# Attention rows as two fp32r parts in two row tiles, with causal masks by matmul and maxima over two banks

**Profile.** One profiled execution on the slowest core, in us unless ns is written; L12 is line 12 of the kernel. 1 busy time (PEld: TensorE's weight loads), 2 busy tenths in 40 slices (PEclk: granted clock), 3 DMA queues, 4 the chain that ended last, 5 costly groups with the idle time before them and its releaser, 6 DMA issues.

```text
span 783.8 us, 13017 instructions
## 1 busy us (share of the span) xinstructions
PE 742.0 (95%) x4024; PEld 496.8 (63%) x4024; DVE 480.4 (61%) x1144; ACT 365.1 (47%) x717; POOL 40.4 (5%) x73
## 2 busy tenths in 40 slices
PE   4999999999999787999998899999899999999998
PEld 3788887888888641343433344343388788888886
DVE  6643366445678889888877688881177543453443
ACT  4433334334076800576666567678824433333331
POOL 4000010000222020000000000000011000000000
PEclk9999999999999995899999899999999999999999
DMA  6223622322012587606426072501002223223241
GB/s 248 82 80 109 252 81 82 120 80 80 1 54 81 162 203 110 99 17 101 78 37 112 6 110 45 72 1 45 0 2 81 81 80 119 82 82 119 81 134 54
DMA packets 36287, 67.89 MB, mean 87 GB/s; under 512 B 12443, under 2 KB 26611, under 8 KB 34419
## 3 DMA queue, kind: packets, MB, share of 16 engines
q1 hardware_dynamic: 36232, 67.19, 32.4%
HBM read 55.84 MB, written 8.59 MB: 82 GB/s over the span
## 4 chain that ended last, share of the span: by engine, by line
PE 76%; DMA 9%; DVE 7%; SPq 4%; issue 2%; ACT 1%; POOL 1%; DVEq 0%
PE bank L527 18%; PE bank L528 18%; PE bank L529 18%; PE bank L697 7%; PE bank L685 7%; DMA rows<-bias_k 6%; PE bank L655 6%; SPq L433 3%; DVE maxp L1145 2%; PE bank L687 1%; DVE masked L1151 1%; DMA qk_scr<-parts 1%; DVE qk L1080 1%; DVE qk_stat L1084 1%; DMA raw<-w_ffn 1%
## 5 line engine op out<-in xcount | busy, mean ns | idle before, releaser
L924 ACT ACTIVATE probs<-bank 128x512 f32<-128x512 f32 (+3 forms) x384 | 166.5, 496 | 118.3 <-PE bank L687 85.3
L655 PE MATMUL bank<-rows 108*128 108x512 bf16 (+3 forms) x384 | 129.3, 352 | 21.2 <-DMA rows<-bias_k 9.7
L527 PE MATMUL bank<-xnT_hi,gu_hi 128*128 128x512 f32 x352 | 139.8, 397 | 2.4 <-DVE xnT_lo L977 2.1
L528 PE MATMUL bank<-xnT_lo,gu_hi 128*128 128x512 f32 x352 | 139.4, 396 | 0.0
L529 PE MATMUL bank<-xnT_hi,gu_lo 128*128 128x512 f32 x352 | 139.2, 396 | 0.0
L1151 DVE CUSTOM_DVE_ANT_0 masked<-bank,masks 128x128 f32<-128x128 f32 (+3 forms) x256 | 119.8, 486 | 31.0 <-PE bank L655 27.7
L685 PE MATMUL bank<-rows 111*128 111x512 bf16 (+3 forms) x384 | 121.4, 336 | 1.9 <-DMA rows<-max_scr 0.9
L1018 DVE TENSOR_TENSOR hid<-bank,silu 128x512 f32<-128x512 f32 x44 | 30.4, 692 | 102.0 <-PE bank L529 96.5
L1145 DVE TENSOR_REDUCE maxp<-bank 128x1 f32<-128x512 f32 x128 | 86.6, 686 | 6.6 <-PE bank L655 5.2
L839 ACT ACTIVATE hid_hi<-hid 128x512 fp32r<-128x512 f32 x44 | 27.8, 632 | 129.0 <-DVE hid L1018 129.0
L685 PEld LDWEIGHTS bank<-rows 111*128 111x128 bf16 x384 | 37.2, 98 | 76.0 <-ACT probs L924 57.3
(11 more groups left out here) (88 smaller groups left out, 870.8 us busy)
## 6 DMA issues: line engine op xcount, KB each, us to landing
raw<-w_ffn SPq DMA_DIRECT2D x44, 768.0 KB, 4.3
rows<-qk_scr SPq DMA_DIRECT2D x51, 128.0 KB
qk_scr<-parts SPq DMA_DIRECT2D x4, 1536.0 KB, 7.1
raw_qkv<-w_qkv SPq DMA_DIRECT2D x1, 3072.0 KB, 11.2
rows<-qk_scr SPq DMA_DIRECT2D x7, 384.0 KB
v_quad<-v_aug SPq DMA_DIRECT2D x8, 336.0 KB, 10.4
x_tok<-x SPq DMA_DIRECT2D x8, 256.0 KB, 5.4
y<-x_tok SPq DMA_DIRECT2D x8, 256.0 KB, 3.6
```

Source lines behind the costliest of these rows:

```text
L527: pe.matmul(dst, a_hi, b_hi, start=start, stop=False)
L528: pe.matmul(dst, a_hi, b_lo, start=False, stop=False)
L655: ins = pe.matmul(ps[:, 0:width], q_rows[0:ROW_MAX, next_slot, h, t * P:(t + 1) * P], k_rows[0:ROW_MAX, next_slot, h, j * HALF:j * HALF + ...
L924: act.activation(probs[:, u % 3, h, 0:width], bank_b(s, u, h)[0][:, 0:width], ACT.Exp).then_inc(probs_done, 1)
```

**Starting point.**

| what | value |
|---|---|
| profiled execution | span 783.8 us |
| TensorE (PE) busy | 742.0 us, 95% |
| VectorE (DVE) busy | 480.4 us, 61% |
| ScalarE (ACT) busy | 365.1 us, 47% |
| score matmuls for the maxima, L655 | x384, 129.3 us |
| final score matmuls, L685 | x384, 121.4 us |
| mask matmuls, L687 | x256, 55.3 us |
| values matmuls, L697 | x768, 82.4 us |
| one weight load of 128x128, bf16 (L685) | 98 ns |
| one weight load of 128x128, fp32r (L527) | 188 ns |
| output copy oT, L908, 128x512 | 597 ns |
| chain that ended last | PE 76%, DMA 9%, DVE 7% |

**Computes.**

```python
qkv = jnp.einsum('bsd,ed->bse', hidden_states, w_qkv)
qkv = jnp.clip(qkv, -CLIP_QKV, CLIP_QKV)
q, k, v = jnp.split(qkv, 3, axis=-1)
q = _layer_norm(q, q_ln_w, q_ln_b)
k = _layer_norm(k, k_ln_w, k_ln_b)
...
scores = jnp.einsum('bqhd,bkhd->bhqk', q, k) * scale
rel = pos[None, :] - pos[:, None]
bias = slopes[:, None, None] * rel.astype(jnp.float32)
scores = jnp.where(rel <= 0, scores + bias, -jnp.inf)
probs = jax.nn.softmax(scores, axis=-1)
attn = jnp.einsum('bhqk,bkhd->bqhd', probs, v).reshape(B, S, D)
return jnp.einsum('bsd,ed->bse', attn, w_out)
```

**Modification.** q and k are split into two fp32r parts instead of three bf16 parts; three products of 16 rows each, four bias rows and two maximum rows make 52 or 54 rows, which fit in 64 partitions. Heads of even and odd number lie in the lower and the upper half of the partitions, so a head pair is computed by two matmuls in two row tiles of 64, each into a bank of its own. The causal mask on the maximum side becomes a bf16 matmul over all 128 rows, and VectorE takes the maxima of two banks (a head pair, or two) in one plain reduce. Ring A has two places of two banks; the values accumulate in one bank instead of two. One ScalarE pass and one VectorE pass per token tile of the splitting fall away; the scratch holds four-byte elements, and the bias rows are copied to DRAM scratch first. Token halves of the first quad are loaded whole, without the separate early load of the queries.

```diff
-PARTS = 3
+PARTS = 2
-Q_RUNS = ((0, 3), (0, 2), (0, 1))
-K_RUNS = ((0, 1), (0, 1), (0, 1), (1, 1), (1, 1), (2, 1))
-N_PAIRS = 6
+Q_RUNS = ((0, 2), (0, 1))
+K_RUNS = ((0, 1), (0, 2))
+N_PAIRS = 3
 ROW_BIAS = N_PAIRS * HD
-N_BIAS = 4 * PARTS
+N_BIAS = 2 * PARTS
+RG = P // 2
...
+def chunk(t, half):
+    diag = t // HT == half
+    return t, half, (t % HT + 1) * P if diag else HALF, diag
+def pairs_of(t, half):
+    return [(((t, half),), (j,)) for j in range(2)]
+EARLY_UNITS = [(((0, 0),), (0, 1)), (((1, 0),), (0, 1))] + pairs_of(2, 0) + pairs_of(3, 0)
+WIDE_UNITS = [u for t in range(HT, NT) for u in pairs_of(t, 0)]
+LATE_UNITS = [(((5, 1),), (0, 1))] + pairs_of(6, 1) + pairs_of(7, 1)
...
+UNITS = [(((0, 0), (4, 1)), (0, 1))] + [u for i in range(len(WIDE_UNITS)) for u in WIDE_UNITS[i:i + 1] + ZIP_UNITS[i:i + 1]]
+assert len(UNITS) == 19 and len(FIRST_UNITS) == 20
...
-        ring_a, ring_b, o_ps = bank[0:3], bank[3:6], bank[6:8]
+        ring_b, o_ps = bank[4:7], bank[7]
...
-        def bank_a(s, parity, k):
+        def unit_a(s, k):
             if isinstance(s, int) and s >= NQ - 1:
-                return last_a, 1
-            return ring_a[(parity + k) % RING], RING
+                return 0, 1
+            return k % 2, 2
...
+            def max_unit(r, unit, slot):
+                chunks, js = unit
+                blocks = [(c, j) for c in chunks for j in js]
+                for i, (c, j) in enumerate(blocks):
+                    t, half, width, diag = chunk(*c)
+                    for a in range(2):
+                        own = slice(a * RG, a * RG + ROW_MAX)
+                        ins = pe.matmul(ring_ps[:, 2 * r + a, i * width:(i + 1) * width],
+                                        rows[own, slot, 0, j, t * P:(t + 1) * P],
+                                        rows[own, slot, 1, j, half * HALF:half * HALF + width],
+                                        start=True, stop=not diag)
+                    for a in range(2 if diag else 0):
+                        ins = pe.matmul(ring_ps[:, 2 * r + a, (i + 1) * width - P:(i + 1) * width],
+                                        steps[:, 0, :], mask[:, 0, :], start=False, stop=True)
+                return ins
...
-                    ins = pe.matmul(ps[:, 0:width], q_rows[0:ROW_MAX, next_slot, h, t * P:(t + 1) * P],
-                                    k_rows[0:ROW_MAX, next_slot, h, j * HALF:j * HALF + width], start=True, stop=True)
+                    ins = max_unit(r, what, next_slot)
...
-                args = (ps[:, 0:width], k_rows[0:N_ROWS, slot, h, kt * P:(kt + 1) * P],
-                        q_rows[0:N_ROWS, slot, h, q0:q0 + width])
-                ins = pe.matmul(*args, start=True, stop=not diag)
+                own, j = slice(h % 2 * RG, h % 2 * RG + N_ROWS), h // 2
+                ins = pe.matmul(ps[:, 0:width], rows[own, slot, 1, j, kt * P:(kt + 1) * P],
+                                rows[own, slot, 0, j, q0:q0 + width], start=True, stop=not diag)
                 if diag:
-                    ins = pe.matmul(ps[:, 0:P], ident_b[:, :], mask[:, :], start=False, stop=True)
+                    ins = pe.matmul(ps[:, 0:P], mask[:, 0, :], steps[:, 0, :], start=False, stop=True)
...
                 if kt == 0:
-                    atleast(pe, oT_done, s * 2 + (b - 1 + 2 * (u // NG)))
+                    atleast(pe, oT_done, s * 2 + (b + 2 * (u // NG)))
...
-                    if diag is None:
-                        dve.reduce_max(maxp[:, h, c:c + 1], ps[:, 0:width], AX_X).then_inc(ring_a_used, 1)
-                    else:
...
-                        dve.tensor_tensor_reduce(masked[:, (parity + k) % RING, 0:width], ps[:, 0:width],
-                                                 masks[:, HALF - width:HALF], 1.0, MASKED, ALU.add, ALU.max,
-                                                 maxp[:, h, c:c + 1]).then_inc(ring_a_used, 1)
+                    reduce_unit(ring_ps[:, 2 * r:2 * r + 2, :], what)
...
+            def reduce_unit(ps, unit):
+                chunks, js = unit
+                t, half, width, diag = chunk(*chunks[0])
+                if len(chunks) == 2:
+                    u, other, width, diag = chunk(*chunks[1])
+                    first, last = 2 * t + half, 2 * u + other
+                    dst = maxp[:, :, :, :, :].rearrange("p a t e j -> p a (t e) j")[:, :, first:last + 1:last - first, :]
+                    src = ps[:, :, 0:4 * width].rearrange("p a (c j w) -> p a c j w", c=2, j=2)
+                elif len(js) == 2:
+                    dst = maxp[:, :, t, half, :]
+                    src = ps[:, :, 0:2 * width].rearrange("p a (j w) -> p a j w", j=2)
+                else:
+                    dst, src = maxp[:, :, t, half, js[0]], ps[:, :, 0:width]
+                dve.reduce_max(dst, src, AX_X).then_inc(ring_a_used, 1)
```

More of the change, by code:

```diff
@@ L67 @@
 LN_INSIDE = {(0, 0): 1, (0, 1): 2, (1, 0): 5}
[L70 to L74, removed]
+def chunk(t, half):
[6 more added lines that the diff above has]
+LATE_UNITS = [(((5, 1),), (0, 1))] + pairs_of(6, 1) + pairs_of(7, 1)
+FIRST_UNITS = EARLY_UNITS + WIDE_UNITS + [(((4, 1),), (0, 1))] + LATE_UNITS
+ZIP_UNITS = LATE_UNITS + EARLY_UNITS[1:]
+UNITS = [(((0, 0), (4, 1)), (0, 1))] + [u for i in range(len(WIDE_UNITS)) for u in WIDE_UNITS[i:i + 1] + ZIP_UNITS[i:i + 1]]
+UNITS += ZIP_UNITS[len(WIDE_UNITS):]
+assert len(UNITS) == 19 and len(FIRST_UNITS) == 20
 KEY_GROUPS = [(b, kt, max(b * HALF, kt * P), kt // HT == b) for b in range(2) for kt in range((b + 1) * HT)]
-NC = len(MAX_CHUNKS)
 NG = len(KEY_GROUPS)
@@ L89, in groups_of, with reduce_work @@
     return [p - LAG for p in range(NG) if (s > 0 or p >= LAG) and (s < NQ or p < LAG)]
+def reduce_work(unit):
+    chunks, js = unit
+    return 2 * len(chunks) * len(js) * chunk(*chunks[0])[2] / 960 + 0.14
 def steps_of(s):
     uses = [[[] for _ in range(QH)] for _ in range(NG)]
+    if s < 0:
+        uses[0][0] = [("max", u) for u in FIRST_UNITS]
+        return uses
     width = [(b + 1) * HALF - q0 for b, kt, q0, diag in KEY_GROUPS]
-    work = [3 + (2 * width[p - LAG] + 3 * width[p - LAG - 1]) / HALF / 5 for p in range(NG)]
-    if s < NQ - 1:
[L101 to L107, removed]
+    work = [0.6 + 1.6 * width[p - LAG] / HALF for p in range(NG)]
+    fixed = [0.0] * NG
+    if s > 0:
+        fixed[OUT_PLACE[0]] += 0.8
+        fixed[OUT_PLACE[1]] += 0.8
+        fixed[0] += 0.9
+    if s < NQ - 1:
+        units = list(UNITS)
+        if s == 0:
+            uses[0][0] += [("max", u) for u in units[:WHILE_MOVED]]
+            units = units[WHILE_MOVED:]
         first = LAG if s == 0 else 0
-        total, count, given = sum(work[first:]), len(chunks), 0
+        whole = sum(reduce_work(u) for u in units) + sum(fixed[first:])
+        due = given = 0.0
         for p in range(first, NG):
[L111 to L114, removed]
+            due += whole * work[p] / sum(work[first:])
+            given += fixed[p]
+            mine = []
+            while units and (given + reduce_work(units[0]) / 2 <= due or p == NG - 1):
+                given += reduce_work(units[0])
+                mine.append(("max", units.pop(0)))
+            for i, use in enumerate(mine):
+                uses[p][2 * (2 * i // len(mine))].append(use)
     if 0 <= s < NQ:
@@ L125 @@
 MAX_PLACE = 1
-EARLY = QH * HT
-EARLY_QUERIES = EARLY + QH * (NT - HT)
+EARLY = len(EARLY_UNITS)
 EARLY_FROM = 4
-WHILE_MOVED = 12
-MAX_BEHIND = 3
+WHILE_MOVED = 5
+MAX_BEHIND = 2
 def n_uses(s):
@@ L178, in macaron_block @@
         ident = place("ident", [P, P], F32)
[L179 to L182, removed]
+        steps = place("steps", [P, 2, P], BF16)
+        mask = place("mask", [P, 2, P], BF16)
         lnw = place("lnw", [P, 2, DT], F32)
@@ L189, in macaron_block @@
         minus_half = place("minus_half", [P, HT], F32)
-        maxp = place("maxp", [P, QH, NC], F32)
+        maxp = place("maxp", [P, 2, NT, 2, 2], F32)
         qk_stat = place("qk_stat", [P, 2, 2, 6], F32)
@@ L225, in macaron_block @@
         qkT = place("qkT", [P, 2, 2, DT, P], F32, B + 56 * KB)
-        qkT_rest = place("qkT_rest", [P, 2, 2, DT, P], F32, B + 64 * KB)
-        rows = place("rows", [P, SLOTS, 2, QH, S], BF16, B)
-        q_rows, k_rows = rows[:, :, 0], rows[:, :, 1]
+        rows = place("rows", [P, SLOTS, 2, 2, S], F32R, B)
         probs = place("probs", [P, 3, QH, HALF], F32, B + 48 * KB)
@@ L232, in macaron_block @@
         aT_lo = place("aT_lo", [P, 2, DT, P], F32R, B + 4 * KB)
-        bank = [ctx.enter_context(nc.psum_tensor(f"bank{i}", [P, 512], F32)) for i in range(8)]
+        ring_ps = ctx.enter_context(nc.psum_tensor("ring_ps", [P, 4, 512], F32))
+        bank = [ring_ps[:, i, :] for i in range(4)]
+        bank += [ctx.enter_context(nc.psum_tensor(f"bank{i}", [P, 512], F32))[:, :] for i in range(4, 8)]
         gate_ps, up_ps, y_ps = bank[0:2], bank[2:4], bank[4:8]
@@ L240, in macaron_block @@
         qk_ps, qkT_ps = [bank[0:2], bank[2:4]], bank[6:8]
```

(107 more changed lines are left out.)

157 lines of the change are left out of this document (56 added, 101 removed).

**Outcome.** Run time went up by 30.6%.

The changed kernel takes 1,039.82 us (median of 4 runs, 1,019.27 to 1,053.81) against 784.41 us of the kernel before in the same session: a ratio of 1.3055, 95% interval 1.2951 to 1.3158. It is 30% slower, and 1,040 us lies far above the predicted range. The runs of a kernel spread here with the length of its stretches at the low TensorE clock, so ratios leave the longest runs out, and where no ratio stands, median and range are given.

A forecast was written before the change was run, and what follows sets the result against it. TensorE was taken to bind, with VectorE close behind. Net 2 to 4 us less per quad, 14 to 28 us in all, and a few more before the quads gave 766 us, range 738 to 826.

The forecast's parts named there:

- the way to the other side: Around each full-height mask, 48 places per quad: two 0.09 us gaps each, 8.6 us per quad; slower by over 1% 0.35.
- the main sum: Seven quad stretches: net 2 to 4 us less per quad, 14 to 28 us in all, plus a few before the quads.
- The saving that wasn't there: TensorE in the quads: maxima and unmasked scores streamed side by side, net 2 to 4 us less per quad.
- the 5.8 us of the sum: TensorE per quad, row tiles side by side: maxima save about 4.0 us, scores without a mask 1.8 us.
- the fp32r rows: TensorE weight loads: as fp32 they take 188 ns instead of 98; no cost per quad given.
- the 32 new mask matmuls: TensorE per quad: 32 mask matmuls of 128 columns at 0.055 us take back 1.8 us.
- the single output bank: Values: one bank instead of two makes the first values of each half wait for its copy of about 0.6 us.
- The reduces: VectorE maxima per quad afterwards: 18,432 columns at 1.04 ns, 19 instructions with 0.15 us fixed cost each, 22.1 us.
- The 29.2 us for the old maxima: VectorE per quad before: 16 full reduces of 0.687 us and 32 masked of 0.485 + 0.083 us; 7 us more than afterwards.
- the 83 ns reads: VectorE before the change: each masked reduce costs 83 ns more on top of its 286 to 684 ns.
- The upper end of 826 us: Whole kernel: height gaps of 8.6 us per quad exceed the saving, ending near 820 us; slower by over 1% 0.35.

**Why the prediction was wrong.**

**The main cause.** The change put full-height mask matmuls (128 rows) between score matmuls of 64 rows, at 48 places of each quad of heads. With each mask as two matmuls of 64 rows in the row tile of its scores, and nothing else altered, the kernel took 809.9 us instead of 1,039.8. The reverse edit agrees: the kernel before, 787.4 us beside it, took 49 us more when only its masks were split, each into two matmuls of 64 rows, of which its 256 added matmuls are an estimated 14 us. Of 33.0 us more per whole quad (65.7 us instead of 32.7), 8.9 us would have been lost at full clock, and 24.1 us went because TensorE ran at 1.2 GHz for most of the stretch.

**The switch of height.** The prediction named this as the way to the other side and priced two gaps of 0.09 us per place. That size was nearly right: 48 places cost 41.6 - 31.65 = 10 us per quad at 2.4 GHz, 0.21 us each, against 8.6 us foretold (31.65 us was read, 41.6 us is reckoned from quads that ran partly at 1.2 GHz). In the timeline a 256-column score with its mask took 0.48 us, against 0.25 us with the same fp32r operands in one height: the mask started 0.32 us after the score instead of 0.21 us, and the next score 0.16 us after the mask instead of 0.04 us. Part of it lies in the weights: a score behind a mask began its weight load only with its matmul. What failed is that the switch was put at 35% and left out of the main sum. The rows that priced it, a gap of 0.09 us ahead of a values group with another tile shape, were direct evidence; nothing in the profile spoke for a height change being free. The Trainium skill says in "TensorEngine Tiling (Array Packing)", Key Properties, that changing the tiling mode, not just the tile, drains TensorE. By that rule this trace agrees, with 0.2 us for the way there and back.

**The clock, which no term held.** This is the step that failed worst. The sum took TensorE at full speed throughout and gave no reason; the quad that it was read from showed 1.00. But other stretches of the same trace showed falls: the first quad had a mean of 0.77, with 0.50 from 300 to 315 us, and a later one 0.90, both soon recovered. In the changed kernel the clock was at 0.50 from before the first quad on, and whole quads passed at 0.50 with TensorE busy all of their 69.23 us. A quad of the same work with more of it at full clock took 55.91 us. The price of low clock came to 24.1 us per whole quad, almost three times the 8.9 us that would be there at full clock. The busy share hid it: a mask of 128 columns that holds up the next matmul by 0.06 us or by 0.16 us is recorded as 0.22 to 0.23 us long either way, so the share stays near 100%. The Trainium skill, "TensorE: Matmul & The Clock Gate", says under What's actually happening that the gate follows how busy TensorE has been; here the profile's busy share stood at 100% while the clock was low, so that share is no measure of what the gate sees.

What is shown is that more places with a height change went with more low clock (kernels of 810, 877, 932 and 1,040 us with 0, 16, 32 and 48 places). With 0 and 16 places each fall of the clock in the quads stood behind a stretch in which TensorE was partly idle; with 32 and 48 it also fell while TensorE was busy all the time (1.00 in the 4 us up to 514 us, 0.50 in the 6 us behind). Why it falls there was not measured by itself: 32 height changes between bf16 scores left a quad at 1.00 and 38.1 us, 32 between fp32r scores in row tiles had quads at 0.50 to 0.75. So the operands or the row tiles take part in it, and how much each of them does stays open.

**The saving that wasn't there.** The sum counted a pair of 512-column matmuls side by side as one of them, 0.22 us, and foretold 2 to 4 us less per quad on TensorE. The pair took 0.34 us, against 0.54 us at full height, so side by side they ran. With the same operands a quad at full clock took 36.3 to 37.4 us with all scores in full height, and 31.65 and 32.90 us with all scores and masks in row tiles: the tiles gave some 4 to 5 us, close to the 5.8 us of the sum. What ate them is the term that the sum named and gave no price, the fp32r rows, whose weights load in 0.19 us instead of 0.10. In full height they made the quad about 5 us longer than the 30.1 to 31.9 us of the kernel before, of which the 32 new mask matmuls are an estimated 1.8 us; how much of the rest is the weight loads alone was not measured, and the full-height figure comes from one run. So even without the switches the quad took 31.65 us and nothing was gained. The other term, the single output bank, cost little: TensorE stood idle 0.8 us ahead of the values matmuls for its copy, in the whole execution.

**VectorE.** The reduces came out as foretold (176.1 us over eight quads, 22.0 us each against 22.1). The saving didn't: a quad's VectorE time fell from 26.2 to 23.4 us where the masks stood in row tiles, by 2.8 us and not by 7. The 29.2 us for the old maxima was more than the whole VectorE time of that quad in its own window row, because recorded durations of successive instructions overlap:

```profile
461.28 0.69 DVE L1145 TENSOR_REDUCE maxp<-bank 128x1 f32<-128x512 f32 x1
461.88 0.28 DVE L1151 CUSTOM_DVE_ANT_0 masked<-bank,masks 128x128 f32<-128x128 f32 x1
```

A reduce of 0.69 us let the next instruction start 0.60 us after its own start, and the 83 ns reads begin before the record of the instruction ahead of them ends (one at 460.14, though that instruction's 0.42 us began at 459.79). Adding the durations counts that time twice, and most for the kernel with the most instructions. It mattered little, since TensorE set the pace in both kernels.

**The range.** The upper end of 826 us set the switches against a saving. Without the saving, the changed kernel at full clock throughout would have taken about 847 us, an estimate from 784 us and seven times 8.9 us, so the range was too low before the clock came in. The clock did the rest, some 190 us: it multiplies the whole stage, while every cost in the sum was added.

**What to carry to other kernels.**

Keep matmuls of one array height together: a mask, a transpose or any helper of another height dropped between row-tiled matmuls cost about 0.2 us there and back here, even if it streams for only 0.055 us; give the helper the height of its neighbours, also if that takes two instructions. Before a change that adds waits between the matmuls of a stage where TensorE binds, ask what the stage would cost at 1.2 GHz, because a stage that already shows short falls of the clock may not come back. Give every term that you name a price, here the weight loads. And check any sum of durations against the busy time of the same window before using it.

**What the runs showed that was not expected.**

The low clock is sticky. A kernel with full-height fp32r scores ran quads at 1.00 in 36.7 us, met 3 to 4 us of nearly idle TensorE, fell to 1.2 GHz and took 68.6 us for the next quad while TensorE was 95% busy; only in the quad after did it recover, in 41.2 us. The kernel before met a like idle stretch near 430 us and was back at 1.00 within 10 us. And a gain from row tiles can be real and still not be seen: they made a quad of fp32r rows 4 to 5 us shorter, and the fp32r rows had made it about as much longer than the bf16 rows that they replaced.
